# Block attention residual norm on one core: batches 2 and 3 through one attention chain, with four adds moved to VectorE

## The chip, the cores and the metric

The kernel runs on one core of a Trainium2 chip, without the other cores. The metric is the time of one execution in microseconds of the device; shown is the median of three runs. The engines are TensorE (PE in the profile, PEld its weight loads), VectorE (DVE), ScalarE (ACT), GpSimd (POOL) and SyncE (SP), which only issues DMAs here.

## The reference

```
x: (4, 1024, 1024) f32; Wk, Wo: (1024, 1024)
block_repr = x.reshape(B, 8, 128, H).sum(axis=2)
keys   = einsum('bnh,kh->bnk', block_repr, Wk);  keys = keys / rms(keys) * rms_weight
scores = einsum('bnh,h->bn', keys, cond[1]);     attn = softmax(scores)
attended = einsum('bn,bnh->bh', attn, block_repr)
p   = attended @ Wo.T                  # one row of 1024 for each batch
y   = x + p                            # p added to every row of the batch
out = x + (y - mean(y)) / sqrt(var(y) + 1e-6) * gamma + beta
```

The output is therefore known per batch only after the batch's row `p` is known, and per row only after the mean and variance of `x + p` are.

## The kernel before

The 4096 rows of x are 32 tiles of 128 x 1024, 8 for each batch; tile t belongs to batch t/8. All of x stays in SBUF. Wk and Wo land in the places of batches 2 and 3 and are transposed by TensorE first, so those batches are loaded after them.

For each batch a chain computes `p`. Its steps, by the names in the code: `sums` (TensorE adds up the rows of the 8 blocks, in four parts) and `r_copy` (ScalarE copies the result), `sums_t` (transposes), `rt_copy` (VectorE), `keys` (four parts), `kk_sum` (ScalarE squares), `score` (VectorE), `rows` (TensorE folds), `row_a` (VectorE), `key_rms` (ScalarE), `row_b` (VectorE), `softmax_exp` (ScalarE), `row_c` (VectorE, the attention weights of the batch), `attn_col` (TensorE spreads them), `col_a` (VectorE), `values` (four parts on TensorE, copied by `v_copy`), `p_rows` (TensorE, p in psB, or psA for batch 0), and `p_copy` (ScalarE copies p to Pb and signals `p_ready`). A side branch, `col_b`, `c_rows` and `rc_copy`, makes from p the rows that the output needs.

For each tile there is a second pipeline. GpSimd adds p to the tile (`add_p`, L279) into one of two buffers x2; ScalarE squares it with the row's mean as bias and sums (`square`, L385); after each group of four tiles ScalarE makes a first reciprocal root (`first_rstd`), GpSimd refines it in ten small instructions (`stats(g)`, L290 to L313), and TensorE turns it into rows (`stat_rows`), which VectorE copies to LT (`lt_copy`, L588). Then TensorE forms two outer products, `a_tile` in psA and `c_tile` in psC, and VectorE does `mult` (X times psA, L592) and `add` (plus psC, L597) in place. SyncE stores two finished tiles at a time. ScalarE also sums each row of x (`rowsum`, L337), wherever there is room.

Every engine works its own list in program order. Each tile t has two places, 2t and 2t+1, on TensorE and VectorE: on TensorE a_tile(t), then at t = 3, 7, 11, ... the stat_rows of the next group, then the chain steps of place 2t, c_tile(t-1), and the steps of place 2t+1. On VectorE it is mult(t), lt_copy of the next group, steps, add(t-1), steps. So tiles 4g to 4g+3 cannot begin on TensorE before GpSimd has finished stats(g), and whatever stands behind stat_rows waits with them. START, TE and VE say at which place each chain step stands, R_AT to P_AT after which tile on ScalarE. GpSimd does stats(0) after tile 3, and stats(g) behind the add of tile 4g+4; before tiles 8, 16 and 24 it waits for the p of the batch (`p_ready` 2, 3, 4).

## Time and profile before

| what | value |
|---|---|
| time, median of 3 runs | 177.11 us (176.95 to 177.21) |
| the profiled execution's own time | 177.01 us |
| its span | 175.3 us |
| PE busy | 145.1 us (83%) |
| DVE busy | 114.7 us (65%) |
| ACT busy | 101.1 us (58%) |
| POOL busy | 95.6 us (55%) |
| HBM traffic | 25.18 MB read, 16.78 MB written, mean 239 GB/s over the span |
| HBM rate while loading (slices of the page) | 405 to 417 GB/s |

The span is from the first instruction to the last; the time has 1.71 us around it. Busy shares say how much an engine did, not whether anybody waited for it: GpSimd has the smallest share of the four, and has no tile to work on before 46 us, when the first p exists. A row of a timeline gives start, duration, engine, line of the kernel, operation, output and inputs, and in brackets how long the engine had been idle before and who released it. PEclk is the clock granted to TensorE: 1.00 is 2.4 GHz and 0.50 is 1.2 GHz.

### The profile page before, as it was taken

The page shows a single profiled execution, that of the slowest core. Times are in us where ns is not written, and L with a number is a line of the kernel's source. Part 1 is how long each engine was busy: PE and PEld are TensorE (multiplying, and loading weights), DVE is VectorE, ACT ScalarE, POOL GpSimd, SP SyncE. Part 2 cuts the span into 40 slices and gives each one's busy share as a digit, 9 for nine tenths or more (in the row PEclk, how much of TensorE's full clock was granted, in tenths as well). Part 3 has the DMA queues.
Part 4 walks back from the last instruction along what each step waited for, and adds up shares of the span by engine and source line. Part 5 has one row for each costly group of instructions (what it writes and reads, how often), then busy time and mean ns, then how long its engine had stood idle before and what let it go on. Part 6 is the DMA issues. An engine that isn't in the chain of part 4 may idle for free.

```text
span 175.3 us, 3353 instructions
## 1 busy us (share of the span) xinstructions
PE 145.1 (83%) x1249; PEld 63.1 (36%) x1249; DVE 114.7 (65%) x191; ACT 101.1 (58%) x209; POOL 95.6 (55%) x134
## 2 busy tenths in 40 slices
...
GB/s 151 407 417 413 409 407 409 408 410 405 406 409 405 408 306 2 4 241 0 239 78 165 103 140 239 201 44 239 0 147 112 222 210 199 152 196 203 239 225 253
DMA packets 10831, 42.17 MB, mean 241 GB/s; under 512 B 552, under 2 KB 576, under 8 KB 10816
## 3 DMA queue, kind: packets, MB, share of 16 engines
...
HBM read 25.18 MB, written 16.78 MB: 239 GB/s over the span
## 4 chain that ended last, share of the span: by engine, by line
POOL 30%; PE 26%; DMA 11%; ACT 10%; issue 10%; DVE 6%; SPq 4%; POOLq 0%; DVEq 0%; ACTq 0%
POOL x L279 23%; DMA X<-in_L_cond_Wo_dram 11%; PE psB L692 8%; PE psC L761 5%; DVE X L597 5%; PE psB L673 4%; ACT x L385 4%; SPq L224 3%; ACT rowjunk L337 2%; PE psA L782 2%; PE psC L782 2%; ACT Pb L371 1%; PE psA L761 1%; PE ps L749 1%; PE psA L727 1%
## 5 line engine op out<-in xcount | busy, mean ns | idle before, releaser
L279 POOL TENSOR_TENSOR x<-X,Pb 128x1024 f32<-128x1024 f32 x32 | 74.9, 2368 | 49.3 <-ACT Pb L371 49.3
L385 ACT ACTIVATE x<-x,negmu 128x1024 f32<-128x1024 f32 x32 | 36.6, 1144 | 16.3 <-POOL x L279 16.0
L597 DVE TENSOR_TENSOR X<-X,psC 128x1024 f32<-128x1024 f32 x32 | 39.0, 1218 | 8.8 <-PE psC L761 7.9
L592 DVE TENSOR_TENSOR X<-X,psA 128x1024 f32<-128x1024 f32 x32 | 38.9, 1215 | 2.6 <-PE psA L761 2.5
L337 ACT ACTIVATE rowjunk<-X 128x1024 bf16<-128x1024 f32 x32 | 33.6, 1050 | 7.5 <-DMA X<-in_x_dram 7.2
L761 PE MATMUL psC<-ROWS,LT 96*128 96x512 bf16 x64 | 27.8, 529 | 9.9 <-DVE X L597 9.9
L761 PE MATMUL psA<-ROWS,LT 96*128 96x512 bf16 x64 | 26.9, 515 | 2.4 <-DVE LT L588 0.8
L673 PE MATMUL psB<-X,ones 128*32 128x512 f32 x128 | 17.0, 646 | 1.6 <-DMA X<-in_x_dram 1.6
L692 PE MATMUL psB<-WkT,rT 128*32 128x256 f32 (+1 forms) x320 | 17.2, 352 | 0.0
L692 PE MATMUL psB<-WoT,rT 128*32 128x256 f32 (+1 forms) x320 | 16.3, 339 | 0.0
L761 PEld LDWEIGHTS psC<-ROWS,LT 96*128 96x128 bf16 x64 | 4.7, 109 | 28.3 <-issue 27.9
L761 PEld LDWEIGHTS psA<-ROWS,LT 96*128 96x128 bf16 x64 | 4.8, 107 | 21.5 <-issue 16.1
L692 PEld LDWEIGHTS psB<-WkT,rT 128*32 128x32 f32 x320 | 9.4, 112 | 5.5 <-issue 2.6
L692 PEld LDWEIGHTS psB<-WoT,rT 128*32 128x32 f32 x320 | 9.5, 109 | 4.7 <-issue 2.7
L782 PE MATMUL psA<-identF,X 128*128 128x128 f32 x64 | 8.6, 277 | 1.2 <-DMA X<-in_L_cond_Wo_dram 0.7
L793 PE MATMUL psC<-ROWS 96*128 96x512 bf16 x22 | 7.0, 483 | 2.9 <-POOL ROWS L248 2.9
L506 DVE COPY rT<-psB 128x128 f32<-128x128 f32 x8 | 1.9, 285 | 10.5 <-PE psB L683 10.5
L605 DVE COPY WoT<-psC 128x512 f32<-128x512 f32 x8 | 5.2, 686 | 4.8 <-PE psC L782 4.8
L782 PE MATMUL psC<-identF,X 128*128 128x128 f32 x64 | 8.3, 273 | 0.0
L605 DVE COPY WkT<-psC 128x512 f32<-128x512 f32 x8 | 5.2, 685 | 4.2 <-PE psC L782 4.1
L782 PEld LDWEIGHTS psA<-identF,X 128*128 128x128 f32 x64 | 6.9, 140 | 2.2 <-DMA X<-in_L_cond_Wo_dram 1.0
L782 PEld LDWEIGHTS psC<-identF,X 128*128 128x128 f32 x64 | 7.2, 140 | 0.0
(115 smaller groups left out, 143.3 us busy)
## 6 DMA issues: line engine op xcount, KB each, us to landing
...
x<-in_L_cond_ln_gamma_dram SPq DMA_DIRECT2D x1, 4.0 KB
x<-in_L_cond_ln_beta_dram SPq DMA_DIRECT2D x1, 4.0 KB
x<-in_cond_dram SPq DMA_DIRECT2D x1, 4.0 KB
```

Source lines behind the costliest of these rows:

```text
L224: sp.dma_start(stage(at)[:, k0:k0 + 3:2, :], dram[:, k0:k0 + 3:2, :]).then_inc(landed[m], 16)
L279: pool.tensor_tensor(x2[:, t % 2, :], X[:, t * H:(t + 1) * H], Pb[:, (t // NT % 2) * H:(t // NT % 2 + 1) * H], ALU.add).then_inc(x2_done, 1)
L337: act.activation(rowjunk[:, :], x_tile(b, j), ACT.Copy, scale=-1.0 / H, accum_out=negx[:, bass.ds(b * NT + j, 1)]).then_inc(rowsum_done, 1)
L385: act.activation(x2[:, j % 2, :], x2[:, j % 2, :], ACT.Square, bias=negmu[:, bass.ds(b * NT + j, 1)], accum_out=sqs[:, bass.ds(b * NT + j, ...
L592: dve.tensor_tensor(x_tile(b, j), x_tile(b, j), psA[:, :], ALU.mult).then_inc(mult_done, 1)
L597: dve.tensor_tensor(x_tile(b, j), x_tile(b, j), psC[:, :], ALU.add).then_inc(final_done, 1)
L605: dve.tensor_copy(WT[:, 4 * h:4 * h + 4, k * P:(k + 1) * P], psC[:, h * HALF:(h + 1) * HALF].rearrange("p (c k) -> p c k", c=4)).then_inc( ...
L673: last = mm(psB[32 * q:32 * q + 32, 0:HALF], ones[:, 3 - i:35 - i], X[:, at:at + HALF], start=(i == 0), stop=(i == NT // 2 - 1))
L692: last = mm(psB[32 * q:32 * q + 32, at + lo:at + lo + n], rT[:, c, :], WT[:, c, k:k + n], start=(c == 0), stop=(c == HC - 1))
L761: last = mm(ps[:, f * HALF:(f + 1) * HALF], LT[:, j // G, (j % G) * P:(j % G + 1) * P], ROWS[0:K3, at + f * HALF:at + (f + 1) * HALF], sta ...
L782: last = nc.tensor.transpose(ps[:, c * P:(c + 1) * P], X[:, at:at + P], identF[:, :])
L793: mm(psC[:, 0:HALF], ROWS[0:K3, 0:P], ROWS[0:K3, 0:HALF], start=True, stop=True)
```

## The change

Four things change.

- The chain of batch 3 is gone. Chain 2 takes sixteen block sums instead of eight, so that its sums, keys, values and row steps serve batches 2 and 3 together; attn_col and col_a are doubled in it, and p_rows, p_copy, c_rows and rc_copy stay once for each batch. Its row operations work on 16 elements instead of 8.
- The p of batch 1 is computed in two halves through the right bank of psB (`p_rows_half`, `p_copy_half`), since the left bank already holds sums of batch 2. neg_mu(1) adds the two partial sums with one more small instruction.
- VectorE adds p to tiles 0 to 3 (`head_add`), with psA as operand, into the places of tiles 28 to 31. The second half of batch 3 is loaded only when these four have been squared. GpSimd begins with tile 4.
- The steps stand in tables, PE_AT, DVE_AT and ACT_AT, instead of START plus offsets, and GpSimd does stats(1) and stats(3) ahead of tiles 8 and 16 instead of behind them.

Cut to its core (`c` is a chain, CHAINS = ((0,), (1,), (2, 3))):

```diff
-        START = {1: -10, 2: 4, 3: 20}
-        KK_AT = {1: 3, 2: 10, 3: 18}
-        RMS_AT = {1: 3, 2: 11, 3: 20}
-        EXP_AT = {1: 3, 2: 13, 3: 20}
-        P_AT = {1: 6, 2: 14, 3: 22}
+        ACT_AT = {1: dict(r_copy=1, kk=3, rms=4, exp=5, v=5, p=(6,)),
+                  2: dict(r_copy=10, kk=13, rms=13, exp=14, v=15, p=(15, 17))}
+        NO_SUM, TWO_SUMS = (0, 1, 2, 3), (4, 5)
...
             load_x(3, 0)
+            sp.wait_ge(sq_done, HEAD)
             load_x(3, 1)
...
-            for t in range(B * NT):
+            pool.wait_ge(p_ready, 1)
+            for t in range(HEAD, B * NT):
                 if t % NT == 0:
                     pool.wait_ge(p_ready, t // NT + 1)
                 add_p(t)
-                if t == G - 1:
+                if t == HEAD + 1:
                     stats(0)
-                if t > G and t % G == 0:
+                if t in (NT - 1, 2 * NT - 1):
+                    stats(t // G)
+                elif t > NT and t % G == 0 and t != 2 * NT:
                     stats(t // G - 1)
...
+            def p_copy_half(b, h):
+                act.wait_ge(pb_psum, 2 * b + h + 1)
+                if h:
+                    act.wait_ge(pt_psum, b + 1)
+                act.activation(Pb[:, bass.ds((b % 2) * H + h * HALF, HALF)], psB[:, HALF:H], ACT.Copy,
+                               accum_out=sumP[:, 4 * b + h:4 * b + h + 1]).then_inc(p_ready if h else p_half_copied, 1)
...
-                done(dve.tensor_scalar(dst, src, sc[7][:, 1:2], None, ALU.mult))
+                for g in range(n):
+                    dst = arow[g].rearrange("o (q u i) -> o q u i", q=4, u=2)[:, :, :, 4 * g:4 * g + 4]
+                    src = by_batch(sc[6], n)[:, g, :, :].unsqueeze(1).broadcast_to([1, 4, 2, 4])
+                    by = inv[:, g:g + 1].unsqueeze(2).unsqueeze(3).broadcast_to([1, 4, 2, 4])
+                    done(dve.tensor_tensor(dst, src, by, ALU.mult))
...
+            def head_add(j):
+                dve.wait_ge(p_ready, 1)
+                dve.wait_ge(w_psum, 4 * HC)
+                dve.tensor_tensor(head_tile(j), x_tile(0, j), psA[:, :], ALU.add).then_inc(y0_done, 1)
...
+            def p_rows_half(b, h):
+                pe.wait_ge(row_step, ROW_BASE[b] + COL_A_DONE[b])
+                pe.wait_ge(v_copied, b + 1)
+                if h:
+                    pe.wait_ge(p_half_copied, 1)
+                p_row(b, 2 * h, HALF, p_halves)
+                pe.wait_ge(p_halves, 2 * b + h + 1)
+                p_row(b, 2 * h + 1, HALF + QK, pb_psum)
+                if h:
+                    p_cols(b)
```

`inv` lies in PSUM. In TensorE's table chain 2 has its last sums at place 11 (tile 5), sums_t at 13, keys at 15 to 18, values at 19 to 22, rows at 20, attn_col at 23, and p_rows at 24 (batch 2, tile 12) and 29 (batch 3).

The first place is GpSimd's list around tile 16, the first tile of batch 2. L331 (L313 before) is the last instruction of a stats, the ten from L308 (L290) on are a stats, and L297 (L279) is add_p. Before:

```order
L279 TENSOR_TENSOR x<-X,Pb 128x1024 [waits sq_done] x3
L279 TENSOR_TENSOR x<-X,Pb 128x1024 [waits sq_done,p_ready]
L290 TENSOR_SCALAR var<-sqs 128x4 [waits stat_step,r0_step]
L293 TENSOR_TENSOR nt<-var,r 128x4 [waits stat_step]
...
L313 TENSOR_TENSOR SM<-RMd,SM 128x4x2x3 [waits stat_step]
L279 TENSOR_TENSOR x<-X,Pb 128x1024 [waits sq_done] x4
```

Now:

```order
L297 TENSOR_TENSOR x<-X,Pb 128x1024 [waits sq_done] x3
L308 TENSOR_SCALAR var<-sqs 128x4 [waits stat_step,r0_step]
L311 TENSOR_TENSOR nt<-var,r 128x4 [waits stat_step]
...
L331 TENSOR_TENSOR SM<-RMd,SM 128x4x2x3 [waits stat_step]
L297 TENSOR_TENSOR x<-X,Pb 128x1024 [waits sq_done,p_ready]
L297 TENSOR_TENSOR x<-X,Pb 128x1024 [waits sq_done] x4
```

The row that waits for p_ready is tile 16: it stood ahead of stats(3) and stands behind it.

The second place is TensorE's list between two stat_rows and the p of batch 2. Before, from stat_rows(1,0) (L749, L752), the group of tiles 8 to 11:

```order
L749 MATMUL ps<-identB,SM 32x128 [waits stat_step]
L752 MATMUL ps<-ROWS 32x256
L673 MATMUL psB<-X,ones 32x512 [waits x_landed3_1]
L761 MATMUL psC<-ROWS,LT 128x512 [waits final_done,lt_ready]
L715 MATMUL ps<-ROWS 128x128 [waits row_step]
L673 MATMUL psB<-X,ones 32x512 x4
L761 MATMUL psA<-ROWS,LT 128x512 [waits mult_done,lt_ready]
L727 MATMUL psB<-Pb,attn 128x256 [waits r_copied,v_copied,row_step]
```

Now, from stat_rows(1,1) (L865, L868), the group of tiles 12 to 15; L784 is the last part of values, L808 attn_col, L822 p_rows:

```order
L865 MATMUL ps<-identB,SM 32x128 [waits stat_step]
L868 MATMUL ps<-ROWS 32x256
L784 MATMUL psB<-WoT,rT 32x256 x8
L877 MATMUL psC<-ROWS,LT 128x512 [waits final_done,lt_ready]
L808 MATMUL ps<-ROWS 128x128 [waits row_step]
L808 MATMUL ps<-ROWS 128x128
L877 MATMUL psA<-ROWS,LT 128x512 [waits mult_done,lt_ready]
L822 MATMUL psB<-vv,attn 128x256 [waits v_copied,row_step]
```

The p of batch 2 followed the stat_rows that wait for stats(2), and now follows those that wait for stats(3).

The third place is ScalarE's list over tiles 13 to 15 of the changed kernel (L434 is square, L377 kk_sum, L383 and L385 key_rms, L358 rowsum, L392 softmax_exp, L442 and L444 first_rstd, L371 v_copy, L399 p_copy):

```order
L434 ACTIVATE x,sqs<-x,negmu 128x1024 [waits x2_done]
L377 ACTIVATE Pb,st<-psB 128x256 [waits x2_done,k_done]
L383 ACTIVATE ROWS<-ps 1x16 [waits row_step]
L385 ACTIVATE ROWS<-ROWS 1x16 [waits row_act]
L358 ACTIVATE rowjunk,negx<-X 128x1024 [waits rowsum_done]
L434 ACTIVATE x,sqs<-x,negmu 128x1024 [waits x2_done]
L392 ACTIVATE ROWS<-ROWS 1x16 [waits row_step]
L358 ACTIVATE rowjunk,negx<-X 128x1024 [waits rowsum_done]
L434 ACTIVATE x,sqs<-x,negmu 128x1024 [waits x2_done]
L442 ACTIVATE r<-sqs,eps_col 128x4 [waits sq_done]
L444 ACTIVATE r<-r 128x4 [waits r0_step]
L371 ACTIVATE vv<-psB 128x256 [waits kv_scored,v_done]
```

Before, these steps of chain 2 stood behind squares 10, 11 and 13, and TensorE and VectorE had them at tiles 4 to 6; now TensorE and VectorE have them at tiles 9 and 10, and ScalarE behind squares 13 and 14.

## Rows read from the trace of the kernel before

**Rows 1.** The page: the chain that ended last, share of the span by line.

```profile
POOL x L279 23%; DMA X<-in_L_cond_Wo_dram 11%; PE psB L692 8%; PE psC L761 5%; DVE X L597 5%; PE psB L673 4%; ACT x L385 4%; SPq L224 3%; ACT rowjunk L337 2%; PE psA L782 2%; PE psC L782 2%; ACT Pb L371 1%; PE psA L761 1%; PE ps L749 1%; PE psA L727 1%
```

**Rows 2.** Timeline of POOL: start, us, engine, line, operation, count, idle before.

```profile
75.44 0.23 POOL L313 TENSOR_TENSOR SM<-RMd,SM 128x24 bf16<-128x24 f32 x1
75.63 9.39 POOL L279 TENSOR_TENSOR x<-X,Pb 128x1024 f32<-128x1024 f32 x4
...
98.20 2.38 POOL L279 TENSOR_TENSOR x<-X,Pb 128x1024 f32<-128x1024 f32 x1 [3.36 <-ACT Pb L371]
...
115.87 6.98 POOL L279 TENSOR_TENSOR x<-X,Pb 128x1024 f32<-128x1024 f32 x3
127.95 2.36 POOL L279 TENSOR_TENSOR x<-X,Pb 128x1024 f32<-128x1024 f32 x1 [5.10 <-ACT Pb L371]
...
154.14 0.19 POOL L290 TENSOR_SCALAR var<-sqs 128x4 f32<-128x4 f32 x1 [1.93 <-ACT r L395]
...
156.66 0.23 POOL L313 TENSOR_TENSOR SM<-RMd,SM 128x24 bf16<-128x24 f32 x1
```

**Rows 3.** Timeline of DVE: the last add of the kernel.

```profile
170.97 1.22 DVE L597 TENSOR_TENSOR X<-X,psC 128x1024 f32<-128x1024 f32 x1 [1.19 <-PE psC L761]
```

**Rows 4.** The page: groups by line, count, busy us, mean ns, idle before.

```profile
L385 ACT ACTIVATE x<-x,negmu 128x1024 f32<-128x1024 f32 x32 | 36.6, 1144 | 16.3 <-POOL x L279 16.0
L337 ACT ACTIVATE rowjunk<-X 128x1024 bf16<-128x1024 f32 x32 | 33.6, 1050 | 7.5 <-DMA X<-in_x_dram 7.2
```

**Rows 5.** Windows: length, busy us of PE, PEld, DVE, ACT, POOL, then PEclk.

```profile
70.00:75.00 5.00, 4.78 (x25) 2.03 (x26) 3.24 (x7) 4.87 (x12) 3.89 (x9) 0.50 0.01 3
75.00:98.00 23.00, 21.55 (x214) 8.12 (x212) 18.16 (x31) 18.74 (x40) 18.92 (x20) 1.00 0.35 138
...
121.00:175.30 54.30, 39.91 (x115) 8.81 (x114) 44.11 (x47) 15.11 (x30) 26.60 (x39) 0.50 0.45 179
```

**Rows 6.** Timeline of PE, pieces at the high clock.

```profile
51.80 3.66 PE L692 MATMUL psB<-WkT,rT 128*32 128x256 f32 x64
...
90.49 0.40 PE L749 MATMUL ps<-identB,SM 128*32 128x128 bf16 x8
...
94.91 1.47 PE L727 MATMUL psB<-Pb,attn 32*128 32x256 f32 x8
96.30 0.61 PE L731 MATMUL ps<-acol,Pb 128*128 128x4 f32 x4
...
104.77 1.07 PE L692 MATMUL psB<-WkT,rT 128*32 128x256 f32 x16
105.78 0.61 PE L761 MATMUL psC<-ROWS,LT 96*128 96x512 bf16 x2
```

**Rows 7.** Timeline of PE, pieces at the low clock.

```profile
72.95 1.94 PE L692 MATMUL psB<-WkT,rT 128*32 128x256 f32 x16
...
123.18 2.54 PE L727 MATMUL psB<-Pb,attn 32*128 32x256 f32 x8
...
126.52 1.01 PE L761 MATMUL psC<-ROWS,LT 96*128 96x512 bf16 x2
```

**Rows 8.** Timeline of DVE: first and last instruction of row_b of chain 3.

```profile
115.40 0.19 DVE L530 SCALAR_TENSOR_TENSOR ps<-ps,ROWS 1x8 f32<-1x8 f32 x1 [0.47 <-ACT ROWS L362]
...
116.51 0.25 DVE L542 TENSOR_SCALAR ROWS<-ps 1x8 f32<-1x8 f32 x1
```

**Rows 9.** Line L551 (row_c): count, ns min/median/max, first and last start.

```profile
L551 DVE TENSOR_SCALAR ROWS<-ROWS x4: 240/926/2334, 40.9 to 118.2; 1x32 f32<-1x32 f32 x4
```

**Rows 10.** Timeline of ACT: kk_sum, end of key_rms, r_copy of 512 columns, and p_copy.

```profile
57.27 0.37 ACT L355 ACTIVATE Pb<-psB 128x256 f32<-128x256 f32 x1
...
59.05 0.21 ACT L362 ACTIVATE ROWS<-ROWS 1x8 f32<-1x8 f32 x1
...
65.19 0.60 ACT L344 ACTIVATE RB<-psB 128x512 f32<-128x512 f32 x1 [1.37 <-PE psB L673]
...
97.01 1.02 ACT L371 ACTIVATE Pb<-psB 128x1024 f32<-128x1024 f32 x1
```

More of the change, by code:

```diff
@@ new lines, in row_sums, with row_a, row_b @@
+            def row_sums(at, n):
+                return psum_rows[:, at:at + 32].rearrange("o (u i) -> o u i", u=2)[:, :, 0:4 * n].rearrange(
+                    "o u (g i) -> o g u i", g=n)
+            def row_a(c):
+                done, after = row_ops(c)
+                n = len(CHAINS[c])
+                dve.wait_ge(rows_psum, c + 1)
+                done(dve.tensor_scalar(by_batch(sc[0], n), row_sums(32, n), 1.0 / H, EPS, ALU.mult, ALU.add))
+            def row_b(c):
+                done, after = row_ops(c)
+                n = len(CHAINS[c])
+                w = slice(0, 8 * n)
+                dve.wait_ge(row_act, 4 * c + 2)
+                done(dve.scalar_tensor_tensor(out=sc[3][:, w], in0=sc[0][:, w], scalar=-0.5, in1=sc[2][:, w],
@@ L559, in col_b @@
[L559 to L565 removed]
+                done(dve.tensor_tensor(each(sc[5]), each(sc[3]), top[:, 0:n].unsqueeze(2).broadcast_to([1, n, 8]),
+                                       ALU.subtract))
@@ L620, in _ @@
             col_b(0)
+            for j in range(HEAD):
+                head_add(j)
             rt_copy(1)
@@ new lines, in p_cols, with p_row @@
+            def p_cols(c):
+                n = 4 * len(CHAINS[c])
+                for s in range(2):
+                    last = mm(psum_pt[:, n * s:n * s + n], v_home(c)[:, s * P:(s + 1) * P], acol[:, 0:n],
+                              start=True, stop=True)
+                last.then_inc(pt_psum, 1)
+            def p_row(b, q, at, done):
+                c = min(b, 2)
+                rows_of = slice(32 * q, 32 * q + 32)
+                mm((psB if b else psA)[:, at:at + QK], attn[b - c][rows_of, :], v_home(c)[rows_of, :],
+                   start=True, stop=True).then_inc(done, 1)
@@ L841, in _ @@
             rows(1)
+            stat_rows(0, 0)
             values(1, 2)
[L843 to L846 removed]
             def chain_steps(place):
[L849 to L869 removed]
@@ L871, in _ @@
-            for place in range(START[1] + TE["attn"], 0):
-                chain_steps(place)
+                for part in range(4):
+                    if place == PE_AT[1]["values"][part]:
+                        values(1, part)
+                if place == PE_AT[1]["attn"]:
+                    attn_col(1)
+                for h in range(2):
+                    if place == PE_AT[1]["p_rows"][h]:
+                        p_rows_half(1, h)
+                if place == PE_AT[1]["c_rows"][0]:
+                    c_rows(1)
```

359 lines of the change are left out of this document (202 added, 157 removed).

## The prediction

> **What bounds the kernel now.** I read the chain that ended last first. By line, GpSimd's add of p has the largest share of it, 23%, and no other tile operation is near [rows 1]. The timeline of GpSimd says why. From 75.63 it adds tiles back to back at 9.39/4 = 2.35 us each; one stats takes from 154.14 to 156.89, 2.75 us [rows 2]. Where it stops, it stops for a p: 3.36 us ahead of tile 16, 5.10 us ahead of tile 24, and 1.93 us ahead of the last stats, which is one square and its reciprocal root on ScalarE. After the last stats at 156.89, VectorE ends at 170.97 + 1.22 = 172.19 [rows 3], so that tail is 15.3 us. The span is 3.1 us longer (the last store), and the profiled time 1.71 us longer than the span.
>
> So the kernel obeys one equation, from the moment tile 16 may start: 16 adds of 2.35 (37.6), four stats (11.0), 1.93 before the last, the tail 15.3, and 3.1 + 1.7 at the end, together 70.6 us. Check with the kernel before: tile 16 starts at 98.20, stats(3) stands behind it (2.75, and about 0.3 of wait), the stop for tile 24 is 5.10: 98.2 + 8.2 + 70.6 = 177.0, the profiled execution's own time (the median is 177.11). **For the changed kernel, where stats(3) is ahead of tile 16 and both p of chain 2 come together, the time is the moment of p_ready(3) (p of batch 2) plus 70.6.** To be no slower it has to come by 106.4 us.
>
> **Durations.** rowsum 1.05, square 1.15 [rows 4]. TensorE at 2.4 GHz: one part of sums, keys or values 1.0, an outer product 0.55, stat_rows 0.6, p_rows 1.5 with 0.5 for the small ones behind [rows 6]; at 1.2 GHz 1.95, 1.0, about 1.0, and 2.55 with 1.0 [rows 7]. VectorE: mult or add 1.22, row_b 116.76 - 115.40 = 1.36 [rows 3, 8]. ScalarE: a copy of 512 columns 0.6, of 1024 columns 1.1 with the read of its sum [rows 10].
>
> **Part 1, four adds on VectorE.** GpSimd loses 4 x 2.35 = 9.4 us of adds. VectorE does nothing between col_b(0) and rt_copy(1) in that time, and four adds of 1.22 end at 50.8, ahead of the transposes. Nothing waits for them longer than it did. If the two engines hindered each other, each add would stand behind one of GpSimd's, 2.35, and the four would end at 55.5, 4.3 us late for rt_copy(1) and all behind it; the other end is 0. Before, VectorE's adds took 1.22 beside a GpSimd that was busy most of the time [rows 3], which is nearest: 0. The gain is worth what GpSimd does with it: after tiles 4 and 5 it needs squares 0 to 3 for stats(0), then stops until ScalarE has squared more, and it can't pass stats(1), which now stands ahead of tile 8. The late load of batch 3 costs nothing: squares 0 to 3 end at about 53, and the 25.18 MB of loads need until about 62 us at the rate of the page's slices, 410 GB/s, so the queue is not empty.
>
> The rule that speaks on this pair of engines is the Trainium skill's, "SBUF — State Buffer", section "SBUF: two separate sides": a VectorE operation with two SBUF inputs or in a two-port mode, and a GpSimd operation, exclude each other for the whole instruction. The adds read psA, so by it they are free. By the same rule row_c, once SBUF to SBUF, is now free of it, with an operand in PSUM.
>
> In rows: row_c's L551 took 0.24 at best and 2.33 at worst [rows 9]; the worst began at 118.2 and ended at 120.57, and GpSimd's second add of the three from 115.87 ended at 120.5 [rows 2]. I take 0.5 for row_c of chain 1 (ends 0.24 and 2.33), 0.95 for its four operations in chain 2, when GpSimd is idle anyway.
>
> **Part 2, p of batch 1 and stats(1).** keys(1) end at 51.80 + 3.66 = 55.46 [rows 6], as before; VectorE and ScalarE are free then. From kk_sum to the end of key_rms it took 59.26 - 57.27 = 2.0 [rows 10]; rows(1) is behind two parts of values, so 58.1 now. mult(0) stands ahead of row_b and ends at 60.6; row_b 62.0; softmax_exp 62.35; row_c 62.9; attn_col 63.4; mult(1) 64.1; col_a 64.5; first half of p on TensorE 65.4. ScalarE copies it behind square 6, 66.8. TensorE meanwhile has a sums part and an outer product; second half and small ones 67.5 to 68.85; copy 69.6. Then rowsum, square 7, root: 72.6. stats(1) ends at **75.4**. Before it ended at 75.67, with tile 8 already added [rows 2]: the 9.4 us are gone here, and 2.35 more.
>
> From 75.4 without any further stop, GpSimd would do tiles 8 to 15 (18.8), stats(2) and stats(3) (5.5) and the 1.93: end of stats(3) at 101.6.
>
> **Part 3, what stops it on the way.** (a) r_copy(2) stands on ScalarE behind square 10. It needs the sums at place 11, which come behind stat_rows of stats(1): six parts, five outer products, stat_rows, c_rows, 9.7 us at the high clock, so 85.1; square 10 is over at 83.6. Squares 11 follow, and stats(2) ends at 91.5. (b) kk_sum(2) and key_rms(2) are behind square 13, softmax_exp(2) behind 14; TensorE has keys at places 15 to 18, and those are behind stat_rows of stats(2). From the end of stats(2): lt_copy and rt_copy 1.5; four parts of keys and three outer products 5.7; kk_sum 0.5; c_tile, add(8), score, mult(10), and two parts of values beside them, rows and row_a: 10.9. key_rms 0.5, then add(9) to 12.3, row_b to 13.75. ScalarE: exp, rowsum, square 15, root, to 17.0. stats(3) ends **19.75** after stats(2), not 11.8: 111.2.
>
> **Part 4, p of batch 2.** p_rows(2) is now behind stat_rows(1,1), and tile 16 behind stats(3): a loop with nothing beside it. stat_rows 0.6, values 1.0, c_tile 0.55, add(10) 1.2, col_a 0.6, p_rows and small ones 2.0, copy 1.1, with signals 7.2. The nearest rows of before are the same steps behind stat_rows(1,0) at 90.49 to tile 16 at 98.20, 7.7 us, with one part of sums more [rows 2, 6]. p_ready(3) at 118.4; time 118.4 + 70.6 = **189.0** with TensorE at 2.4 GHz all the way.
>
> **Part 5, the clock.** TensorE is idle from 69.4 to stats(1), from 88 to stats(2), and from 104 to stats(3): 6, 4 and 7 us. In the trace it ran 70 to 75 at 0.50, 1.2 GHz, then 75 to 98 at 1.00 with 21.6 of 23 us busy, and from 121 on at 0.50 to the end with less to do [rows 5]. So I let each of these three pieces start with 4 us at 1.2 GHz. After stats(1): r_summed at 87.1 and stats(2) ends at 93.4. After stats(2): 21.2 instead of 19.75, 114.6. After stats(3): 9.5 instead of 7.2, 124.1. Plus 70.6: **194.7**. With the low clock for all of it, which TensorE had in 54 us at the end before, the same sums give stats(2) at 94, stats(3) at 117, and 11 us for the loop: 128 + 70.6 = 198.6.
>
> The Trainium skill, "TensorE: Matmul & The Clock Gate", section "Part 1: The HAM clock gate", has the throttled clock as the default and activity as what releases it: by that B would have no case, and A or D would come, as the traces so far bear out.
>
> **Costs near nothing.** Fewer chain steps (about 8 us of TensorE, 3 us of VectorE) are hidden: in the last stage GpSimd sets the pace (12.15 us for four tiles, VectorE eight operations of 1.22, 9.8, and a copy). Doubled row steps, sixteen elements for eight: in the numbers above. p_copy(3) at tile 17 is awaited less than 1 us. The extra step of neg_mu(1) 0.2, behind stats(1). Without that cover each would cost its duration.
>
> **Rivals.**
> - A, the loops as above with the clock mixed: 194.7. For it: each wait follows from program order; the clock of rows 5. 50%.
> - B, the same at 2.4 GHz: 189.0. For it: the clock may stay up through the gaps, or steps overlap that I put in a row; against it: 70 to 75 in rows 5. 24%.
> - C, the loop of part 4 alone, the stops of part 3 hidden: 101.6 + 7.2 = 108.8, time 179.4; with a low clock or half of part 3, up to 185. Against it: ScalarE's order allows no square 14 before row_a. 13%.
> - D, low clock throughout and a later stats(1) (its chain at 1.2 GHz costs 2 us more): 198.6 to 201. 8%.
> - E, not slower: GpSimd never waits for p of batch 2 because TensorE reaches p_rows(2) while GpSimd is still adding. Then stats(3) at 101.6 + 70.6 = 172.2, the 5.10 of tile 24 saved. It decides from p_ready(3) at 106.4 down. Against it: p_rows(2) is behind stat_rows(1,1), so 7.2 us always lie between. Shorter steps alone don't do it: from B's 118.4 they would have to save 12 us. 5%.
>
> **How the numbers follow.** The likeliest is A, 194.7. About 0.2% is what a measurement of this kernel can tell from no change; of E's 5% one is for that, four for faster; slower 95%. The range must hold A and B whole and the nearer part of D and C: 186 to 200.
>
> **What would show it.** In the profile of the changed kernel: GpSimd idle from the end of stats(3) to tile 16 for 7 to 11 us, released by p_copy; no stop worth speaking of at tile 24; stats(1) ending near 75.4 and stats(3) between 111 and 117; ScalarE waiting behind square 13 for keys and behind that for row_a; PEclk at 0.5 after each of the three gaps. It is wrong if stats(3) ends before 105, if tile 16 starts within 5 us of it, or if VectorE, not GpSimd, sets the pace of tiles 16 to 31.

## The result: 198.5 us, slower by 12%

The changed kernel takes 198.5 us (median of four executions: 197.22, 197.39, 199.6, 199.82), the kernel before, on the same chip, 177.03 (176.76 to 177.21). The ratio is 1.1214, with a 95% interval of 1.1117 to 1.1312. The profiled execution is the one of 197.22 us. Of its page:

```profile
span 195.5 us, 3060 instructions
PE 141.5 (72%) x1109; PEld 57.9 (30%) x1109; DVE 114.4 (59%) x186; ACT 99.5 (51%) x203; POOL 86.3 (44%) x130
PEclk9999999999999965899699858555555555555555
L297 POOL TENSOR_TENSOR x<-X,Pb 128x1024 f32<-128x1024 f32 x28 | 65.4, 2361 | 55.1 <-ACT Pb L399 49.0
```

Every engine has less to do than before (145.1, 114.7, 101.1 and 95.6 us there), and all of them are idle more. GpSimd has 28 adds instead of 32 and waits 55.1 us ahead of them, 39.7 of which lie ahead of its first tile. What it waits ahead of its stats is not in that number. Its timeline (the columns are those of [rows 2]; L297 adds p, L308 begins a stats and L331 ends it) says where:

```profile
45.68 4.72 POOL L297 TENSOR_TENSOR x<-X,Pb 128x1024 f32<-128x1024 f32 x2 [39.67 <-ACT Pb L399]
52.72 0.19 POOL L308 TENSOR_SCALAR var<-sqs 128x4 f32<-128x4 f32 x1 [2.31 <-ACT r L444]
...
60.82 2.35 POOL L297 TENSOR_TENSOR x<-X,Pb 128x1024 f32<-128x1024 f32 x1 [1.96 <-ACT x L434]
72.44 0.20 POOL L308 TENSOR_SCALAR var<-sqs 128x4 f32<-128x4 f32 x1 [9.27 <-ACT r L444]
...
74.98 0.23 POOL L331 TENSOR_TENSOR SM<-RMd,SM 128x24 bf16<-128x24 f32 x1
75.17 11.67 POOL L297 TENSOR_TENSOR x<-X,Pb 128x1024 f32<-128x1024 f32 x5
90.52 0.19 POOL L308 TENSOR_SCALAR var<-sqs 128x4 f32<-128x4 f32 x1 [3.67 <-ACT r L444]
93.06 0.23 POOL L331 TENSOR_TENSOR SM<-RMd,SM 128x24 bf16<-128x24 f32 x1
93.25 7.00 POOL L297 TENSOR_TENSOR x<-X,Pb 128x1024 f32<-128x1024 f32 x3
111.19 0.19 POOL L308 TENSOR_SCALAR var<-sqs 128x4 f32<-128x4 f32 x1 [10.94 <-ACT r L444]
113.73 0.23 POOL L331 TENSOR_TENSOR SM<-RMd,SM 128x24 bf16<-128x24 f32 x1
123.30 9.30 POOL L297 TENSOR_TENSOR x<-X,Pb 128x1024 f32<-128x1024 f32 x4 [9.33 <-ACT Pb L399]
135.71 2.35 POOL L297 TENSOR_TENSOR x<-X,Pb 128x1024 f32<-128x1024 f32 x1 [3.12 <-ACT x L434]
138.46 0.20 POOL L308 TENSOR_SCALAR var<-sqs 128x4 f32<-128x4 f32 x1 [0.40 <-ACT r L444]
...
141.19 9.30 POOL L297 TENSOR_TENSOR x<-X,Pb 128x1024 f32<-128x1024 f32 x4
```

The bracket ahead of each piece is the idle time. Three stops lie between stats(1) and tile 16: 3.67, 10.94 and 9.33 us, 23.9 together, where the kernel before had one of 3.36 [rows 2]. Tile 16 starts at 123.30 instead of 98.20, 25.1 us later. That is the stops (20.6 more), tile 8, which before was already added when stats(1) ended (2.35), and stats(3), now ahead of tile 16 (2.75), less the 0.46 by which stats(1) ends earlier: 25.2. Behind tile 16 some comes back: stats(3) is done, and the stop of 5.10 us ahead of tile 24 is gone (the row at 141.19, whose last tile is 24, has no bracket; behind it only the 1.93 ahead of the last stats is left, which the kernel before has too). Against that stand two stops that the kernel before did not have there, 3.12 ahead of tile 20 and 0.40 ahead of stats(4). From tile 16 to the end of the time it takes 73.9 us instead of 78.8. 25.1 - 4.9 = 20.2, and 177.01 + 20.2 = 197.2.

What holds GpSimd up is seen on ScalarE, whose timeline of the changed kernel has (L365 r_copy, L377 kk_sum, L383 the first of key_rms, L399 p_copy):

```profile
87.11 0.60 ACT L365 ACTIVATE RB<-psB 128x512 f32<-128x512 f32 x1 [3.63 <-PE psB L765]
...
101.67 0.38 ACT L377 ACTIVATE Pb<-psB 128x256 f32<-128x256 f32 x1 [4.79 <-PE psB L784]
...
105.20 0.18 ACT L383 ACTIVATE ROWS<-ps 1x16 f32<-1x16 f32 x1 [3.06 <-DVE ps L585]
...
122.10 1.02 ACT L399 ACTIVATE Pb<-psB 128x1024 f32<-128x1024 f32 x1 [4.83 <-PE ps L815]
...
132.35 1.02 ACT L399 ACTIVATE Pb<-psB 128x1024 f32<-128x1024 f32 x1 [3.11 <-PE psB L822]
```

Each of these is a chain step of batches 2 and 3 that waits for TensorE or VectorE. Behind r_copy, kk_sum, key_rms and the second p_copy stand squares of tiles that GpSimd had already added; behind the first p_copy stands none, as tile 16 itself waits for that p. And TensorE (L865 begins stat_rows, L765 is a part of sums, L784 of keys or values, L822 p_rows) waits in its turn for GpSimd:

```profile
75.27 0.61 PE L865 MATMUL ps<-identB,SM 128*32 128x128 bf16 x8 [5.98 <-POOL SM L331]
...
76.14 1.94 PE L765 MATMUL psB<-X,ones 128*32 128x512 f32 x8
...
80.96 1.06 PE L765 MATMUL psB<-X,ones 128*32 128x512 f32 x8
...
93.35 0.42 PE L865 MATMUL ps<-identB,SM 128*32 128x128 bf16 x8 [3.39 <-POOL SM L331]
...
114.02 0.61 PE L865 MATMUL ps<-identB,SM 128*32 128x128 bf16 x8 [7.15 <-POOL SM L331]
...
119.55 1.50 PE L822 MATMUL psB<-vv,attn 32*128 32x256 f32 x8 [0.67 <-DVE acol L630]
...
128.80 1.01 PE L877 MATMUL psC<-ROWS,LT 96*128 96x512 bf16 x2 [0.55 <-DVE X L686]
129.74 2.54 PE L822 MATMUL psB<-vv,WkT 32*128 32x256 f32 x8
```

GpSimd waits for a square, ScalarE for a chain step, TensorE, with the chain step behind stat_rows, for GpSimd's stats. For a part of each loop GpSimd still has tiles to add (93.25 to 100.25, for instance); what lies beyond that is its stop.

### The profile page after: what moved, and what is told of

The parts are those of the page before. It is cut to its first block, busy times and chain, and to the rows that moved or that the text cites. A ratio compares the mean times of both kernels' runs of the same rounds, so it can differ in the third digit from the quotient of the medians.

```text
span 195.5 us, 3060 instructions
## 1 busy us (share of the span) xinstructions
PE 141.5 (72%) x1109; PEld 57.9 (30%) x1109; DVE 114.4 (59%) x186; ACT 99.5 (51%) x203; POOL 86.3 (44%) x130
## 4 chain that ended last, share of the span: by engine, by line
PE 37%; POOL 19%; ACT 11%; DVE 11%; DMA 10%; issue 6%; SPq 4%; POOLq 0%; ACTq 0%
POOL x L297 12%; PE psB L784 11%; DMA X<-in_L_cond_Wo_dram 10%; PE psC L877 8%; DVE X L686 6%; PE psB L765 4%; ACT x L434 4%; PE psB L822 3%; ACT rowjunk L358 3%; SPq L241 2%; PE psA L898 2%; PE psA L877 2%; PE psC L898 2%; PE ps L865 1%; ACT X L434 1%
## 5 line engine op out<-in xcount | busy, mean ns | idle before, releaser
L297 POOL TENSOR_TENSOR x<-X,Pb 128x1024 f32<-128x1024 f32 x28 | 65.4, 2361 | 55.1 <-ACT Pb L399 49.0
L434 ACT ACTIVATE x<-x,negmu 128x1024 f32<-128x1024 f32 x28 | 32.0, 1143 | 20.4 <-POOL x L297 20.2
L358 ACT ACTIVATE rowjunk<-X 128x1024 bf16<-128x1024 f32 x32 | 33.6, 1050 | 7.8 <-DMA X<-in_x_dram 7.5
L865 PE MATMUL ps<-identB,SM 128*32 128x128 bf16 x64 | 4.5, 287 | 27.2 <-POOL SM L331 27.2
L765 PE MATMUL psB<-X,ones 128*32 128x512 f32 x128 | 17.5, 644 | 1.2 <-DMA X<-in_x_dram 1.2
L672 DVE COPY LT<-ps 96x512 bf16<-96x512 bf16 x8 | 3.4, 421 | 23.9 <-PE ps L868 23.7
L308 POOL TENSOR_SCALAR var<-sqs 128x4 f32<-128x4 f32 x8 | 1.6, 194 | 28.7 <-ACT r L444 28.5
L784 PE MATMUL psB<-WoT,rT 128*32 128x128 f32 (+1 forms) x256 | 12.9, 344 | 0.0
L784 PE MATMUL psB<-WkT,rT 128*32 128x128 f32 (+1 forms) x256 | 12.7, 344 | 0.0
L877 PEld LDWEIGHTS psA<-ROWS,LT 96*128 96x128 bf16 x64 | 5.1, 110 | 23.6 <-issue 20.7
L865 PEld LDWEIGHTS ps<-identB,SM 128*32 128x32 bf16 x64 | 2.5, 121 | 32.3 <-POOL SM L331 32.3
L784 PEld LDWEIGHTS psB<-WkT,rT 128*32 128x32 f32 x256 | 7.2, 112 | 4.9 <-issue 1.8
L784 PEld LDWEIGHTS psB<-WoT,rT 128*32 128x32 f32 x256 | 7.2, 113 | 4.2 <-issue 2.5
```

The lines of the kernel that those rows point to most:

```text
L297: pool.tensor_tensor(x2[:, t % 2, :], X[:, t * H:(t + 1) * H], Pb[:, (t // NT % 2) * H:(t // NT % 2 + 1) * H], ALU.add).then_inc(x2_done, 1)
L358: act.activation(rowjunk[:, :], x_tile(b, j), ACT.Copy, scale=-1.0 / H, accum_out=negx[:, bass.ds(b * NT + j, 1)]).then_inc(rowsum_done, 1)
L434: act.activation(y, y, ACT.Square, bias=negmu[:, bass.ds(b * NT + j, 1)], accum_out=sqs[:, bass.ds(b * NT + j, 1)]).then_inc(sq_done, 1)
L765: last = mm(psB[32 * q:32 * q + 32, 0:HALF], ones[:, 7 - i:39 - i], X[:, at:at + HALF], start=(i == 0), stop=(i == 4 * len(CHAINS[c]) - 1))
L784: last = mm(psB[32 * q:32 * q + 32, at + lo:at + lo + n], rT[:, c, :], WT[:, c, k:k + n], start=(c == 0), stop=(c == HC - 1))
L865: last = nc.tensor.transpose(ps6h[lo:lo + KR, t * P:(t + 1) * P], SM[:, t, :], identB[:, :])
```

## The experiments

One number is the same in every kernel of this section that has the changed tables, and it makes their profiles comparable: from tile 16 to the end, without a stop, it takes 70.6 us by the prediction. Measured: 70.4 or 70.5 in the six profiled executions below that have no such stop. So only the start of tile 16 and the stops behind it are told.

### The stop at tile 10 (r_copy_late)

```diff
-                  2: dict(r_copy=10, kk=13, rms=13, exp=14, v=15, p=(15, 17))}
+                  2: dict(r_copy=11, kk=13, rms=13, exp=14, v=15, p=(15, 17))}
```

> r_copy(2) stands on ScalarE behind square 11 instead of square 10. In the changed kernel ScalarE waited 3.6 us for it from 83.4 and GpSimd 3.67 us ahead of stats(2), which ended at 93.25. Theory (three stops in a row, each on the path): stats(2) ends at 89.6, TensorE goes into stat_rows(1,0) without a gap and at 2.4 GHz, stats(3) ends about 4 us earlier (110), the loop behind it stays 9.4 us, time 193. Rival (the keys of chain 2, not stats(2), time everything behind, since r_copy itself comes no earlier): stats(3) within 1 us of 113.9, time 196 to 197.

One execution: 194.95 us, the kernel before 176.72. Timeline of GpSimd, the ends of stats(1) and stats(2):

```profile
76.45 0.23 POOL L331 TENSOR_TENSOR SM<-RMd,SM 128x24 bf16<-128x24 f32 x1
...
90.94 0.23 POOL L331 TENSOR_TENSOR SM<-RMd,SM 128x24 bf16<-128x24 f32 x1
```

14.5 us from the one to the other instead of 18.1, which is 5 adds, a stats and no stop. So 3.6 us was the price of this stop, and nothing else of it: the stop ahead of stats(3) stays (10.81), since ScalarE's wait there is for keys, and those stand behind stat_rows. TensorE no longer stood idle ahead of the stat_rows that follow stats(2) and ran the keys behind them at 2.4 GHz (1.07 us a part), and from stats(2) to stats(3) it still took 20.6 us instead of 20.7, because TensorE now waited 1.2 us for VectorE's rt_copy. The time is 2.3 us less and not the 4 that I had expected, since stats(1) itself ended 1.5 later.

### The stop at tile 13 (chain_behind_15)

```diff
-                  2: dict(r_copy=10, kk=13, rms=13, exp=14, v=15, p=(15, 17))}
+                  2: dict(r_copy=10, kk=15, rms=15, exp=15, v=15, p=(15, 17))}
```

> kk_sum(2), key_rms(2) and softmax_exp(2) stand on ScalarE behind square 15 instead of behind 13 and 14. Theory: squares 14 and 15 are no longer behind the keys and row_a of chain 2, so stats(3) ends about 105 instead of 113.9, before TensorE needs it; no idle gap ahead of stat_rows(1,1); the loop to p_ready(3) runs at 2.4 GHz; tile 16 starts at 115 to 116 instead of 123.3; time 189 to 190. Rival (the chain's own length sets p, wherever ScalarE does its squares): tile 16 within 2 us of 123.3 and the time 195 or more.

One execution: 196.09 us. GpSimd's add of tile 16:

```profile
122.25 9.30 POOL L297 TENSOR_TENSOR x<-X,Pb 128x1024 f32<-128x1024 f32 x4 [12.48 <-ACT Pb L399]
```

stats(1) ended 4.1 later than in the changed kernel (the clock, see the last section), so places are read from there. stats(3) came 11.7 us after stats(2), three adds, a stats and one square, instead of 20.7: the stop of 9 us is gone. But tile 16 waits longer, 12.5 instead of 9.3, and from stats(1) to tile 16 it takes 42.9 instead of 48.1: of the 9 us, 5.2 are gained, 3.2 are paid ahead of tile 16, where the rest of the chain is what is late now, and 0.7 at the stop ahead of stats(2). I had expected 7.8; p_rows ran at 1.2 GHz (2.54 us) too. By the marks set before the run, tile 16 within 2 us of 123.3 and 195 us or more, it is the rival that came true, but 4.1 us of that is the late stats(1); from stats(1) on the result lies between the two.

### The stop behind tile 19 (p3_copy_late)

```diff
-                  2: dict(r_copy=10, kk=13, rms=13, exp=14, v=15, p=(15, 17))}
+                  2: dict(r_copy=10, kk=13, rms=13, exp=14, v=15, p=(15, 19))}
```

> p_copy of batch 3 stands on ScalarE behind square 19 instead of square 17. Theory: the 3.12 us that GpSimd stood ahead of tile 20 and the 0.40 ahead of stats(4) are the only thing that the forecast left out; they go, nothing comes for them at tile 24, and the time is 193.7 (123.3 + 70.6 = 193.9 by the sum). Rival: the wait for p of batch 3 comes back at tile 24 or ahead of stats(4), and the time stays within 1 us of 197.2.

One execution: 198.99 us, not the 193.7 expected, again with stats(1) 4.2 late and 1.0 us more of stops ahead of tile 16. GpSimd from tile 16:

```profile
128.54 11.63 POOL L297 TENSOR_TENSOR x<-X,Pb 128x1024 f32<-128x1024 f32 x5 [9.34 <-ACT Pb L399]
140.26 0.19 POOL L308 TENSOR_SCALAR var<-sqs 128x4 f32<-128x4 f32 x1
```

Five adds in a row, and stats(4) without a stop. From tile 16 to the end of the time: 198.99 - 128.54 = 70.45, where the changed kernel has 73.92. The stop is worth 3.5 us, it is p_copy(3) behind square 17, and by 70.6 the rest of the prediction's equation holds.

### All three moved (all_three)

```diff
-                  2: dict(r_copy=10, kk=13, rms=13, exp=14, v=15, p=(15, 17))}
+                  2: dict(r_copy=11, kk=15, rms=15, exp=15, v=15, p=(15, 19))}
```

> The three moves on ScalarE together: r_copy(2) behind square 11, kk_sum, key_rms and softmax_exp of chain 2 behind square 15, p_copy of batch 3 behind square 19. Theory: 4 + 7.8 + 3.5 us come off, time about 182, still slower than before, because p of batch 2 stands behind stats(3) and tile 16 behind p: GpSimd idle 7 to 10 us ahead of tile 16. Rival 1 (the loop was an effect of the late squares): GpSimd idle under 3 us there and the time under 176. Rival 2 (the stops hide one another): 186 or more.

Four executions: 186.74 us (186.55 to 187.0), ratio 1.0573, interval 1.055 to 1.0595. GpSimd at stats(2), stats(3) and tile 16:

```profile
91.90 0.23 POOL L331 TENSOR_TENSOR SM<-RMd,SM 128x24 bf16<-128x24 f32 x1
...
101.06 0.19 POOL L308 TENSOR_SCALAR var<-sqs 128x4 f32<-128x4 f32 x1 [1.93 <-ACT r L444]
...
116.16 11.62 POOL L297 TENSOR_TENSOR x<-X,Pb 128x1024 f32<-128x1024 f32 x5 [12.32 <-ACT Pb L399]
```

ScalarE's order holds nothing up any more, and 11.8 us of the 21.5 come back. TensorE comes to the stat_rows that need stats(3) at 105.95, 2.1 us after stats(3) has ended, so it doesn't wait for GpSimd there either. I had said 182 by theory 1 and 186 or more by its rival, and the rival is right: stops in a row hide one another. From stats(2) at 92.1 to tile 16 at 116.16 it is 24 us: the chain from keys to p on TensorE and VectorE, with the work of the tiles between its steps, and p_rows at 1.2 GHz (2.54 us). That points to the place of the chain on TensorE and VectorE, at tiles 9 and 10 against tiles 4 to 6 before, for the ten us that are left; this run alone does not show it. The runs with the chain early, below, test it.

### The clock kept up (clock_kept)

Matmuls that nobody reads are issued ahead of the waits of stat_rows of groups 1, 2 and 3; the rest is the changed kernel.

```diff
+                for _ in range({1: 22, 2: 13, 3: 26}.get(gi, 0)):
+                    mm(ps6[0:KR, 0:HALF], ROWS[0:K3, 0:KR], ROWS[0:K3, 0:HALF], start=True, stop=True)
                 pe.wait_ge(stat_step, STAT_STEPS * (gi + 1))
```

> The changed kernel with small matmuls that nobody reads (96 rows, 32 columns of weights, 512 streamed) ahead of the three stat_rows for which TensorE stood idle: 22 in the 6 us gap, 13 in the 3.4 us gap, 26 in the 7.2 us gap. Theory (the clock has its own price, some 5 us of the 21): PEclk stays at 1.00 over the gaps, the sums behind stats(1), the keys behind stats(2) and the steps behind stats(3) run at 2.4 GHz, stats(2) comes 2 us sooner, tile 16 5 us sooner, time 192. Rival 1 (these matmuls don't hold the clock): 197 to 200. Rival 2 (the clock isn't what made those steps slow): PEclk stays up and the time is 197.

Two executions: 194.7 us (194.53, 194.87), ratio 1.0983, interval 1.0951 to 1.1015. I had expected 192; stats(1) ended 2.8 us later than in the changed kernel, and that is the difference. Windows across the three places (columns as in [rows 5]):

```profile
78.00:82.00 4.00, 4.00 (x32) 1.13 (x30) 2.59 (x7) 1.60 (x3) 4.00 (x2) 1.00 0.00 0
...
94.30:98.00 3.70, 3.19 (x41) 1.29 (x45) 2.34 (x5) 1.67 (x4) 3.70 (x3) 1.00 0.23 89
...
114.00:118.00 4.00, 3.32 (x33) 1.47 (x33) 2.82 (x11) 0.38 (x1) 0.01 (x1) 1.00 0.00 0
```

and across the same places in the changed kernel:

```profile
75.20:79.50 4.30, 4.23 (x23) 0.98 (x27) 1.81 (x7) 1.88 (x3) 4.30 (x3) 0.50 0.01 4
...
93.20:97.00 3.80, 3.65 (x28) 1.18 (x29) 2.04 (x4) 1.68 (x4) 3.80 (x3) 0.55 0.22 87
...
113.90:118.50 4.60, 4.48 (x32) 1.80 (x33) 1.82 (x6) 0.38 (x1) 0.07 (x1) 0.61 0.00 0
```

From stats(1) to tile 16 it now takes 43.4 us instead of 48.1, and the loop from stats(3) to tile 16 7.4 instead of 9.3. So the clock costs 4.7 us of the 20.2, and with that gone the stops are still 2.0, 9.9, 7.4 and 2.7 us. Tile 16 starts here:

```profile
121.38 9.30 POOL L297 TENSOR_TENSOR x<-X,Pb 128x1024 f32<-128x1024 f32 x4 [7.37 <-ACT Pb L399]
```

The clock isn't the main cause. This run also tests the prediction's sum for 2.4 GHz: from stats(1) to tile 16 it has 118.4 - 75.4 = 43.0 us, measured 43.4.

### The adds on VectorE alone (head_adds_alone)

The kernel before, with head_add on VectorE, its four places on GpSimd left out, stats(0) behind tile 5, the late load of batch 3, and the row sums moved as in the change.

```diff
-            for t in range(B * NT):
+            pool.wait_ge(p_ready, 1)
+            for t in range(HEAD, B * NT):
...
-                if t == G - 1:
+                if t == HEAD + 1:
                     stats(0)
...
+            for j in range(HEAD):
+                head_add(j)
```

> The kernel before with only the four adds of p on VectorE (and stats(0) behind tile 5, the load behind square 3, the row sums moved as in the change). Theory: GpSimd gets to tile 8 sooner and waits there for p of batch 1 (ready at 70.1 before), so nothing is gained: 176 to 178, GpSimd idle 9 us more ahead of tile 8. Rival (the adds are worth what they take off GpSimd): 9.4 us less, 167 to 168.

Four executions: 178.87 us (178.41 to 179.36), ratio 1.0099, interval 1.0071 to 1.0128. GpSimd's adds of tiles 6, 7 and 8:

```profile
60.65 2.36 POOL L285 TENSOR_TENSOR x<-X,Pb 128x1024 f32<-128x1024 f32 x1 [4.91 <-ACT x L397]
66.87 2.35 POOL L285 TENSOR_TENSOR x<-X,Pb 128x1024 f32<-128x1024 f32 x1 [3.85 <-ACT x L397]
71.22 2.36 POOL L285 TENSOR_TENSOR x<-X,Pb 128x1024 f32<-128x1024 f32 x1 [2.00 <-ACT Pb L378]
```

GpSimd has 9.4 us less to do and stops 10.8 us for squares and for p of batch 1. I had expected the whole stop ahead of tile 8, for p; 8.8 us of it lie ahead of tiles 6 and 7, for squares, and the time is 0.9 us above the 176 to 178 expected. Tile 8 starts at 71.22 instead of 70.16 in the profile of before, and every later p is as late: the stop at tile 24 is 5.11 (5.10 in [rows 2]). Alone the edit costs 1 to 2 us; which of its parts makes tile 8 late is not shown.

### The chain early (chain_early, chain_early_stats1_behind, chain_earlier_still)

If the chain's place is the cause, moving it forward must bring the time back with the shared chain, the halves and the adds on VectorE left in. chain_early moves sums_t from place 13 to 9 and the steps behind it on TensorE and VectorE by 4 places, which is two tiles (the expectation says four tiles; it means places), except the last side branch. On ScalarE r_copy moves from square 10 to 8 and kk_sum from 13 to 12, and p_copy of batch 3 stands behind square 19, as in p3_copy_late:

```diff
-                 2: dict(sums=(0, 4, 6, 7, 8, 9, 10, 11), sums_t=13, keys=(15, 16, 17, 18), values=(19, 20, 21, 22),
-                         rows=20, attn=23, p_rows=(24, 29), c_rows=(26, 34))}
+                 2: dict(sums=(0, 4, 5, 5, 5, 5, 5, 5), sums_t=9, keys=(11, 12, 13, 14), values=(15, 16, 17, 18),
+                         rows=16, attn=19, p_rows=(20, 25), c_rows=(22, 34))}
...
+                  2: dict(r_copy=8, kk=12, rms=13, exp=14, v=15, p=(15, 19))}
```

> The changed kernel with chain 2 four tiles earlier: the six parts of sums behind the second half of p_rows(1), in the gap in which TensorE waits for stats(1); sums_t at place 9, keys 11 to 14, values 15 to 18, p_rows(2) at 20; ScalarE has r_copy behind square 8, kk_sum behind 12, key_rms behind 13, softmax_exp behind 14, p_copy behind 15 and 19. p of batch 2 then stands behind stats(2), no longer behind stats(3). Theory (the program order is the whole cause): no stop of GpSimd at stats(2) and stats(3), tile 16 at 102 to 104, time 173 to 175, below the kernel before. Rival (the shared chain is too long in itself, its doubled steps set p): tile 16 at 108 or later, time 179 or more.

> As chain_early, with stats(1) behind tile 8 again. Theory: tile 8 is added while GpSimd would wait for square 7, so stats(2) and all behind it come 2.35 us earlier: tile 16 at 100 to 101, time 171 to 172. Rival: p of batch 2 is then what is awaited and the time is that of chain_early.

chain_early: 178.57 and 184.48 us, instead of the 173 to 175 expected. The profile is of 184.48:

```profile
114.02 11.62 POOL L297 TENSOR_TENSOR x<-X,Pb 128x1024 f32<-128x1024 f32 x5 [2.58 <-ACT Pb L399]
```

stats(1) ended at 79.2 there, 4 us late again. From it to tile 16 it takes 34.8 us instead of 48.1, so 13.3 come back. chain_early_stats1_behind has this beside it:

```diff
-                if t in (NT - 1, 2 * NT - 1):
+                if t == 2 * NT - 1:
...
-                elif t > NT and t % G == 0 and t != 2 * NT:
+                elif t >= NT and t % G == 0 and t != 2 * NT:
```

Now stats(1) follows tile 8 again, as before. Four executions: 178.67, 178.82, 180.12 and 185.19 us, ratio without the last one 1.012, interval 1.0065 to 1.0174.

```profile
108.35 11.63 POOL L297 TENSOR_TENSOR x<-X,Pb 128x1024 f32<-128x1024 f32 x5 [2.58 <-ACT Pb L399]
```

I had expected 171 to 172 and missed by 7; the times are those of chain_early, as the rival had it. ScalarE still waits 5.08 us for the keys, and GpSimd has stops of 1.98, 4.43 and 2.58. But tile 16 starts at 108.35 instead of 123.30, and behind it 70.5 us pass with no stop: 15 of the 25 us are back, and 3.5 behind tile 16.

chain_earlier_still takes two more places on TensorE and VectorE (row_a three), and kk_sum, key_rms, softmax_exp and v_copy stand one tile earlier on ScalarE:

```diff
+                 2: dict(sums=(0, 4, 5, 5, 5, 5, 5, 5), sums_t=7, keys=(9, 10, 11, 12), values=(13, 14, 15, 16),
+                         rows=13, attn=17, p_rows=(18, 23), c_rows=(20, 32))}
...
+                  2: dict(r_copy=8, kk=11, rms=12, exp=13, v=14, p=(15, 19))}
```

> As chain_early_stats1_behind, with chain 2 two places earlier again, so that keys, kk_sum, score, rows and row_a lie ahead of the stat_rows that wait for stats(2): sums_t at place 7, keys 9 to 12, rows and row_a 13, p_rows(2) 18, p_rows(3) 23; on ScalarE kk_sum behind square 11, key_rms 12, softmax_exp 13, v_copy 14. In the profile of chain_early_stats1_behind r_copy was over at 78.1 while sums_t came at 81.95 and keys at 85.6, and ScalarE then waited 5.1 us for the keys and GpSimd 4.4 us ahead of stats(3) and 2.6 us ahead of tile 16. Theory (what is left over is still program order, not the shared chain): those three stops go or fall under 1 us together, tile 16 at 101 to 103, time 172 to 174, below the kernel before (177.1). Rival (the shared chain is too long between stats(1) and tile 16, wherever its steps stand): tile 16 at 106 or later, time 177 or more.

Six executions: 172.84, 172.86, 176.38, 176.64, 177.34 and 180.82 us; the kernel before, eleven: 176.88 (176.63 to 177.76). The profile is of 172.86:

```profile
99.57 0.19 POOL L308 TENSOR_SCALAR var<-sqs 128x4 f32<-128x4 f32 x1 [5.01 <-ACT r L444]
...
102.36 11.62 POOL L297 TENSOR_TENSOR x<-X,Pb 128x1024 f32<-128x1024 f32 x5
```

Tile 16 waits for no p, which is what the prediction's case E wanted (102.36 + 70.6 = 173.0, measured 172.86). Of the three stops that should have gone, 5.01 us are left ahead of stats(3), where there were 9.0 in all. So the shared chain, the halves and the adds on VectorE can be had at no loss, and 4 us faster in two executions of six, which are also the only two within the 172 to 174 expected; the median is no better than before.

### Is the spread the gaps of TensorE? (chain_earlier_still_filled)

The longer an execution of chain_earlier_still, the lower mostly its mean granted clock: 0.783, 0.783, 0.756, 0.756, 0.765 and 0.739 in the order above.

```diff
+            def fill(n):
+                for _ in range(n):
+                    mm(ps6[0:KR, 0:HALF], ROWS[0:K3, 0:KR], ROWS[0:K3, 0:HALF], start=True, stop=True)
...
             def attn_col(c):
+                fill({1: 4, 2: 7}.get(c, 0))
...
             def stat_rows(b, g):
+                fill({1: 3, 2: 3, 3: 8}.get(gi, 0))
```

> chain_earlier_still again, with matmuls that nobody reads (96x32 by 96x512, about 0.2 us each at 2.4 GHz) ahead of the waits in which TensorE stood idle: 4 and 7 ahead of attn_col of chains 1 and 2, 3, 3 and 8 ahead of the stat_rows of groups 1, 2 and 3. The six executions of that kernel lay from 172.8 to 180.8 us, the longer the lower their mean granted clock (0.783 to 0.739). Theory 1, gaps of TensorE decide when the clock falls, and that decides the time: with the gaps filled all executions end near 172.5 to 173.5, and the spread is under 1 us; the profile has PEclk at 1.0 past 95 us and stats(3) released before 102. Theory 2, the clock falls after so much high-clock work whatever the gaps are: the extra matmuls bring the fall forward or leave it, executions still spread from 173 to 181, and the median stays near 176.5 or rises by up to 1 us.

Six executions: 173.0, 175.1, 176.61, 178.06, 179.86 and 181.24 us, median 177.33, at clocks of 0.815, 0.801, 0.785, 0.785, 0.768 and 0.754. The spread is as wide as before, and theory 1 falls. The marks of theory 2 came true, but nothing here shows its reason. Windows of the one of 179.86:

```profile
62.00:66.00 4.00, 3.38 (x12) 1.28 (x10) 2.99 (x6) 3.83 (x8) 1.79 (x1) 0.83 0.69 275
66.00:70.00 4.00, 4.00 (x13) 0.67 (x14) 1.40 (x2) 0.69 (x2) 0.00 (x0) 0.50 0.00 0
```

The clock fell to 1.2 GHz at about 65 us with TensorE busy 3.4 of 4 us there and without a pause behind it, and stats(1) ended at 79.5. What decides in which execution this happens stays open.

### One edit of the change that is good (row_c_psum_operand)

The kernel before, with the factor of row_c read from PSUM, as the change has it:

```diff
-                done(dve.reciprocal(sc[7][:, 1:2], sc[7][:, 0:1]))
+                done(dve.reciprocal(in_psum[7][:, 0:1], sc[7][:, 0:1]))
...
-                done(dve.tensor_scalar(dst, src, sc[7][:, 1:2], None, ALU.mult))
+                by = in_psum[7][:, 0:1].unsqueeze(2).unsqueeze(3).broadcast_to([1, 4, 2, 4])
+                done(dve.tensor_tensor(dst, src, by, ALU.mult))
```

> The kernel before with one edit of the change: the reciprocal of row_c lies in PSUM, so L551 becomes a tensor_tensor with an operand in PSUM. Theory (L551 waited for GpSimd's instruction to end, since both read SBUF only): it takes 0.2 to 0.3 us in all four chains instead of 0.24, 1.32, 0.53 and 2.33; p of batch 3 comes 2 us sooner, of batch 1 1 us sooner, time 174 to 176. Rival (its length came from something else, as the 32 strided elements): 1 us and more as before, time 177.

Five executions: 174.45 us (174.3 to 174.5), ratio 0.9853, interval 0.9832 to 0.9874. The line's row, and GpSimd's add of tile 24:

```profile
L552 DVE TENSOR_TENSOR ROWS<-ROWS,ps x4: 194/194/195, 40.7 to 117.9; 1x32 f32<-1x32 f32 x4
```
```profile
125.39 2.36 POOL L279 TENSOR_TENSOR x<-X,Pb 128x1024 f32<-128x1024 f32 x1 [2.81 <-ACT Pb L371]
```

The same 32 elements took 240, 926 and 2334 ns (shortest, median, longest) before [rows 9], and each of the three that took longer than 240 ended within 0.1 us of the end of a GpSimd add. The edit changes the operation (TENSOR_SCALAR to TENSOR_TENSOR) together with the place of the factor, so it doesn't tell which of the two frees it. The longest, of chain 3, stood right on the path to the p of batch 3: the stop at tile 24 falls from 5.10 [rows 2] to 2.81, which is 2.3, and the time by 2.4. The 1 us expected for p of batch 1 didn't show: GpSimd stops 0.66 us ahead of tile 8, and stopped 0.65 before. This version beats both kernels in each of its five executions.

## Why the prediction was right, and where not

The forecast of 194.7 us by case A (range 186 to 200) named the right sign and the right mechanism; the median is 3.8 us above it, and the profiled execution 2.5. Point by point, in that execution:

- **Part 1 and the port.** The four adds started at 45.63 and took 4.61 us together, beside two adds of GpSimd. No wait of the one for the other is seen: each head_add took 1.15 and each of GpSimd's adds 2.36. The rule in the Trainium skill, "SBUF — State Buffer", section "SBUF: two separate sides", locks a VectorE operation against GpSimd only with two SBUF inputs or in a two-port mode; the trace agrees. row_c took 0.19 us each time, where I had taken 0.5. The 9.4 us went into the stops at 52.72 to 72.44, as said; head_adds_alone shows a small loss where I had costed 0.
- **Part 2.** stats(1) ended at 75.21, forecast 75.4. That it is so close is luck in part: in the runs whose tables are the same up to there, r_copy_late, all_three, chain_behind_15 and p3_copy_late, it ended at 76.7, 77.7, 79.3 and 79.5, and the forecast had no term for that.
- **Part 3, a.** stats(2) ended at 93.29, forecast 93.4; r_copy at 87.11, forecast 87.1. r_copy_late shows the cause.
- **Part 3, b.** stats(3) ended 20.7 us after it, forecast 21.2. chain_behind_15 shows the cause. But the stop is not additive: without it, part of it comes back ahead of tile 16.
- **Part 4.** From there to tile 16 9.3 us, forecast 9.5. The release was p_copy. From stats(1) to tile 16 the sum of A has 124.1 - 75.4 = 48.7 us, measured 48.1.
- **Part 5.** After each gap 1.94 us for a piece that takes 1.06 at 2.4 GHz, and the clock back after 3.5 to 4.7 us. clock_kept prices it at 4.7 us; the forecast had 124.1 - 118.4 = 5.7.
- **The step that failed** is the term "p_copy(3) at tile 17 is awaited less than 1 us", under the costs near nothing. It measured 3.11 us on ScalarE, and 3.12 + 0.40 on GpSimd. p_rows(3) stands on TensorE behind c_rows(2) and three outer products, one of which waits 0.55 for VectorE, and takes 2.54 us at 1.2 GHz; it ended at 132.3, when ScalarE had been done with square 17 for 3 us. I had taken p of batch 3 to come together with that of batch 2, as the bold sentence of the prediction says. p3_copy_late takes the term away, and 70.45 is left of 73.92. With it the equation gives 123.30 + 70.6 + 3.5 = 197.4, measured 197.22. What else deviates is small and of the other sign: tile 16 at 123.30 for 124.1.
- "No stop worth speaking of at tile 24" holds, so the shared chain did what it was to do; the price stood ahead of tile 16.
- The median is 1.3 us over the profiled execution because two of the four executions took 2.4 us longer, at a mean clock of 0.743 instead of 0.757. No part of the forecast had that.

Of the rivals, B (2.4 GHz, 189.0) is refuted by the windows and C (179.4) by the two stops of Part 3. D (198.6 to 201) holds the two longer executions and nearly the median by its number, but in the profiled one its reason is not there: there stats(1) was not late, and the clock was at 1.00 from 97.0 to 106.8 us; the two longer ones have no profile. E's reason, no wait for p of batch 2, is seen only in chain_earlier_still and chain_earlier_still_filled, with the chain six places forward on TensorE, stats(1) behind tile 8 and p_copy of batch 3 two tiles later, and its time only in their shortest executions.
